# Another order of the attention step on every engine, operand work on GpSimd started by VectorE's progress, and the row maximum in two bf16 terms

### What is the reference?

```python
inner = -einsum(q_hyp[..., :1], k_hyp[..., :1]) + einsum(q_hyp[..., 1:], k_hyp[..., 1:])
dist = arccosh(maximum(-inner, 1.0 + 1e-06))
scores_hyper = -(dist * dist) / curv_k
scores = (1.0 - alpha) * (q @ k.T / sqrt(D)) + alpha * scores_hyper
scores = where(causal, scores, -inf)
y = (softmax(scores) * spike_mask) @ v
```

### What was edited?

GpSimd's operand work is cut in three (`vectors`, `upper`, `lower`), each part started by a signal of VectorE; `vectors` makes the same four products and two copies as before, one step earlier. The maximum is split into two terms: the first is the upper 16 bits of the fp32 value, the second the rounded rest. On VectorE the square of a chunk stands apart from its score, and six floors come ahead of six scores. TensorE attends chunks 2 to 5 in the next step, the exponentials have six buffers in place of four (the two more lie in tiles that are idle at the time), and ScalarE evacuates the last maximum behind its first square roots. `pick` loses its third diagonal, and two instructions that set it up go.

```diff
             group(NG - 1, 1, last=True)
 
+        PD = 6
+
+        def weights_of(b, k):
+
+            u = k % PD
+            if u < 4:
+                return pt[:, u, :].rearrange("p (n q) -> p n q", q=P)
+            home = yatt[:, NT - 8:NT, :] if b < NB - 5 else hs[:, 0:8, :]
+            return home[:, (u - 4) * 4:(u - 3) * 4, :]
+
         def items(prev, work):
 
 
             if prev and work:
-                return [("floor", 0), ("floor", 1), ("mix", 0), ("floor", 2), ("floor", 3), ("mix", 1), ("floor", 4),
-                        ("floor", 5), ("mix", 2), ("mix", 3), ("mix", 4), ("mix", 5)]
+                return [("floor", c) for c in range(NC_)] + [("mix", c) for c in range(NC_)]
             return [("floor" if work else "mix", c) for c in range(NC_)]
 
...
+            def operand(n):
+
+                t, side = divmod(n, 2)
+                given = vec[:, t, 2 * side:2 * side + 2, :, :].unsqueeze(3).broadcast_to([P, 2, H, 2, D])
+                both = stk[:, :, side, t, :, :, :]
+                return both[:, :, :, slots[side][0], :], both[:, :, :, slots[side][1], :], given
+
+            def upper(b):
+
+                pool.wait_ge(tok_step, b * TS + 6)
+                reuse(pool, opd_ok, b * 32)
+                for n in range(4):
+                    high, low, given = operand(n)
+                    nc.gpsimd.tensor_scalar(high, given, 1.0, 0.0, ALU.mult, ALU.add).then_inc(tok_step, 1)
+                pool.wait_ge(tok_step, b * TS + 10)
+
+            def lower(b, first, end):
+
+                for n in range(first, end):
+                    high, low, given = operand(n)
+                    last = nc.gpsimd.tensor_tensor(low, given, high, ALU.subtract)
+                    last.then_inc(tok_ok if n == 3 else tok_step, 1)
+                if end == 4:
+                    pool.wait_ge(tok_step, b * TS + 13)
+                    pool.wait_ge(tok_ok, b + 1)
 
             def factors(b, par, first):
...
-            MS = 4
-
             def split_max(b, par, c):
 
                 tt, rows, quads = CHUNKS[c]
                 nh = 2 * len(quads)
                 u = c % 2
-                k0 = (b * NC_ + c) * MS
                 pool.wait_ge(sc_ok, b * NC_ + c + 1)
                 m = mxs[:, par, tt * H:(tt + 1) * H].rearrange("p (g r) -> p r g", r=4)
                 m = m[:, rows[0]:rows[0] + 2, quads[0]:quads[0] + len(quads)]
-                term = [mterm[:, u, i * nh:(i + 1) * nh].rearrange("p (r g) -> p r g", r=2) for i in range(3)]
-                rest = [mrest[:, u, i, 0:nh].rearrange("p (r g) -> p r g", r=2) for i in range(2)]
+                top = mxs[:, par, tt * H:(tt + 1) * H].bitcast(BF16).rearrange("p (g r b) -> p b r g", r=4, b=2)[:, 1]
+                top = top[:, rows[0]:rows[0] + 2, quads[0]:quads[0] + len(quads)]
+                term = [mterm[:, u, i * nh:(i + 1) * nh].rearrange("p (r g) -> p r g", r=2) for i in range(2)]
                 reuse(pool, mt_ps, b * NC_ + c - 1)
                 pool.sem_inc(seen)
-                nc.gpsimd.tensor_copy(term[0], m).then_inc(mt_step, 1)
-                pool.wait_ge(mt_step, k0 + 1)
-                nc.gpsimd.tensor_tensor(rest[0], m, term[0], ALU.subtract).then_inc(mt_step, 1)
-                pool.wait_ge(mt_step, k0 + 2)
-                pool.sem_inc(seen)
-                nc.gpsimd.tensor_copy(term[1], rest[0]).then_inc(mt_step, 1)
-                pool.wait_ge(mt_step, k0 + 3)
-                nc.gpsimd.tensor_tensor(rest[1], rest[0], term[1], ALU.subtract).then_inc(mt_step, 1)
-                pool.wait_ge(mt_step, k0 + 4)
-                pool.sem_inc(seen)
-                nc.gpsimd.tensor_copy(term[2], rest[1]).then_inc(mt_ok, 1)
+                nc.gpsimd.tensor_copy(term[0], top).then_inc(mt_ok, 1)
+                nc.gpsimd.tensor_tensor(term[1], m, top, ALU.subtract).then_inc(mt_ok, 1)
 
             def add_roots(s, par, c):
                 pool.wait_ge(s_ok, s * NC_ + c + 1)
                 nc.gpsimd.tensor_tensor(za[:, par, c, :], za[:, par, c, :], zb[:, c, :], ALU.add).then_inc(zp_ok, 1)
 
             def step(s, par, has_prev=True, has_two=True, work=True, build=True):
-                if has_prev and not has_two:
-                    pool.wait_ge(fac_ok, 2)
+
+                b, bpar = s - 1, 1 - par
                 if work:
                     factors(s, par, not has_prev)
-                if build and has_prev:
-                    tokens(s + 1)
-                for c in range(NC_):
...
+                    return
+                if build:
+                    pool.wait_ge(x_ok, b * NC_ + 1)
+                    upper(s + 1)
+                    pool.wait_ge(x_ok, b * NC_ + 2)
+                    lower(s + 1, 0, 3)
+                split_max(b, bpar, 0)
+                if build:
+                    pool.wait_ge(z_ok, s * ZV + 1)
+                    lower(s + 1, 3, 4)
+                split_max(b, bpar, 1)
+                if work:
+                    add_roots(s, par, 4)
+                split_max(b, bpar, 2)
+                if work:
+                    add_roots(s, par, 5)
+                split_max(b, bpar, 3)
+                if work:
+                    pool.wait_ge(z_ok, (s + 1) * ZV)
+                    values(s, par, False)
+                split_max(b, bpar, 4)
+                if s + 2 < NB:
+                    pool.wait_ge(x_ok, (b + 1) * NC_)
+                    vectors(s + 2)
+                split_max(b, bpar, 5)
+
+            for b in range(2):
+                vectors(b)
+                upper(b)
+                lower(b, 0, 4)
...
 
                 nh = 2 * len(CHUNKS[c][2])
-                pe.wait_ge(mt_ok, b * NC_ + c + 1)
+                pe.wait_ge(mt_ok, (b * NC_ + c) * 2 + 2)
                 reuse(pe, mr_ok, b * NC_ + c)
-                nc.tensor.transpose(mxt[0:3 * nh, c % 2, :], mterm[:, c % 2, 0:3 * nh],
+                nc.tensor.transpose(mxt[0:2 * nh, c % 2, :], mterm[:, c % 2, 0:2 * nh],
                                     identb[:, :]).then_inc(mt_ps, 1)
...
                 if has_prev and work:
                     prod(2)
                     prod(3)
+                    if has_two:
+                        turn(a, par, 5)
+                        attend(a, par, 2)
                     prod(4)
                     prod(5)
+                    if has_two:
+                        attend(a, par, 3)
                     prod(6)
-                    if has_two:
-                        turn(a, par, 5)
                     prod(7)
                     if has_two:
-                        attend(a, par, 3)
-                    for pos in range(8, 10):
-                        prod(pos)
+                        attend(a, par, 4)
+                    prod(8)
                     turn_max(b, bpar, 0)
-                    if has_two:
-                        attend(a, par, 4)
-                    prod(10)
+                    prod(9)
+                    turn(b, bpar, 0)
                     turn_max(b, bpar, 1)
-                    turn(b, bpar, 0)
                     if has_two:
                         attend(a, par, 5)
-                    prod(11)
+                    prod(10)
                     turn(b, bpar, 1)
-                    turn_max(b, bpar, 2)
                     if has_two:
                         untangle(a)
+                    turn_max(b, bpar, 2)
                     attend(b, bpar, 0)
+                    turn(b, bpar, 2)
+                    prod(11)
+                    turn_max(b, bpar, 3)
+                    attend(b, bpar, 1)
+                    turn(b, bpar, 3)
+                    produce(s + 1, 1 - par, build, True, 0, free=(s, users[-2]))
+                    turn_max(b, bpar, 4)
+                    turn(b, bpar, 4)
+                    produce(s + 1, 1 - par, build, True, 1, free=(s, users[-1]))
+                    turn_max(b, bpar, 5)
+                    return
...
-                    reuse(act, pv_ok, b * HALVES + k - 3)
-                    nc.scalar.activation(pt[:, k % 4, :], tra[j][:, :], ACT.Exp).then_inc(exp_ok, 1)
+                    reuse(act, pv_ok, b * HALVES + k - PD + 1)
+                    nc.scalar.activation(weights_of(b, k), tra[j][:, :].rearrange("p (n q) -> p n q", q=P),
+                                         ACT.Exp).then_inc(exp_ok, 1)
 
             def evac_max(b, c):
-                rows = slice(MB, MB + 6 * len(CHUNKS[c][2]))
...
-                        if has_two and c in (0, 5):
-
-                            act.wait_ge(t_ps, (s - 2) * HALVES + (10 if c == 0 else 12))
+                        if has_two:
+                            act.wait_ge(t_ps, (s - 2) * HALVES + 2 * c + 2)
                         act.wait_ge(w_ok, s * NC_ + c + 1)
                         nc.scalar.activation(za[:, par, c, :], zb[:, c, :], ACT.Sqrt,
                                              scale=0.5 / (HS * HS)).then_inc(s1_ok, 1)
                         act.wait_ge(s1_ok, s * NC_ + c + 1)
```

(135 more changed lines are left out.)

8 lines of the change are left out of this document (1 added, 7 removed).

### Where does the old version spend its time?

The page is one execution under the profiler, slowest core; times in us unless marked ns, Lnnn a source line. Parts: engine busy times, 40 slices in busy tenths (PEclk is TensorE's granted clock), DMA queues, the critical chain, the costliest instruction groups (busy, mean ns, idle before and its releaser), DMA issues.

```text
span 993.1 us, 16477 instructions
## 1 busy us (share of the span) xinstructions
PE 652.4 (66%) x5210; PEld 518.4 (52%) x5210; DVE 779.4 (78%) x2356; ACT 591.4 (60%) x868; POOL 563.5 (57%) x969
## 2 busy tenths in 40 slices
PE   2540257887877877977887877879935404866750
PEld 1320035765755755756755756758834304866750
DVE  5798899999999999999999999997657401656661
ACT  3541887787687787787697687785352101443441
POOL 3340366766766667667657667534243277677653
PEclk9885568988988988979978989989975555978885
DMA  8130021121112111112112112104000026344400
GB/s 264 55 68 18 0 35 30 23 43 22 23 28 38 23 30 36 22 22 44 22 23 44 23 22 43 22 2 111 1 1 1 28 107 244 102 134 134 126 19 12
DMA packets 88069, 50.78 MB, mean 51 GB/s; under 512 B 69403, under 2 KB 82078, under 8 KB 87984
## 3 DMA queue, kind: packets, MB, share of 16 engines
q1 hardware_dynamic: 81968, 32.82, 15.0%
q0 software_dynamic: 6016, 16.92, 5.1%
HBM read 21.12 MB, written 12.35 MB: 34 GB/s over the span
## 4 chain that ended last, share of the span: by engine, by line
DVE 40%; PE 23%; issue 12%; POOL 10%; ACT 10%; DMA 2%; DVEq 1%; SPq 0%; POOLq 0%; ACTq 0%
DVE za L1434 12%; PE yps L815 8%; DVE za L1441 7%; DVE zb L1412 5%; PE tra L793 4%; DVE za L1448 4%; POOL rows_d L634 3%; ACT za L1152 3%; POOL out_x L648 3%; PE tra L788 2%; ACT zb L1155 2%; POOL zb L654 2%; PE score L714 1%; ACT pt L1125 1%; POOL var L654 1%
## 5 line engine op out<-in xcount | busy, mean ns | idle before, releaser
L1434 DVE SCALAR_TENSOR_TENSOR za<-za,acb 128x256 f32<-128x256 f32 (+1 forms) x512 | 209.9, 474 | 2.9 <-ACT za L1118 2.9
L815 PE MATMUL yps<-pt,vone 128*72 128x128 f32 x1536 | 195.9, 283 | 0.0
L815 PEld LDWEIGHTS yps<-pt,vone 128*72 128x72 f32 x1536 | 178.3, 149 | 6.0 <-issue 3.2
L734 PE MATMUL score<-opd 32*128 32x128 f16 (+1 forms) x1024 | 86.6, 272 | 143.2 <-DVE mxs L1441 85.2
L1441 DVE CUSTOM_DVE_ANT_0 za<-score,za 128x256 f32<-128x256 f32 (+1 forms) x512 | 150.1, 353 | 21.8 <-DVE za L1434 20.1
L553 POOL CAST mterm<-mxs 128x4 bf16<-128x4 f32 (+1 forms) x96 | 49.2, 513 | 167.4 <-DVE mxs L1441 158.2
L793 PE MATMUL tra<-ident,za 128*128 128x128 f32 x768 | 135.8, 307 | 0.0
L734 PEld LDWEIGHTS score<-opd 32*128 32x128 f16 x1024 | 31.5, 97 | 196.2 <-DVE mxs L1441 98.1
L1125 ACT ACTIVATE pt<-tra 128x512 f32<-128x512 f32 x192 | 106.1, 595 | 19.3 <-PE tra L793 17.0
L1412 DVE TENSOR_SCALAR zb<-score 128x1024 f32<-128x1024 f32 x96 | 113.2, 1217 | 5.1 <-PE score L734 5.1
L793 PEld LDWEIGHTS tra<-ident,za 128*128 128x128 f32 x768 | 104.0, 161 | 3.0
(11 more groups left out here) (213 smaller groups left out, 1252.2 us busy)
## 6 DMA issues: line engine op xcount, KB each, us to landing
rows_d<-za SPq DMA_DIRECT2D x1, 5280.0 KB, 21.3
za<-rows_d SPq DMA_DIRECT2D x10, 528.0 KB, 3.9
za<-in_w,zb POOLq DMA_INDIRECT x40, 3.9
out_x<-zb,za POOLq DMA_INDIRECT x40, 2.3
xin<-in_x SPq DMA_DIRECT2D x1, 512.0 KB, 4.7
opd<-stk SPq DMA_TRANSPOSE x32, 4.3
rows_d<-big,zb POOLq DMA_INDIRECT x32, 2.4
big<-in_wo SPq DMA_DIRECT2D x1, 256.0 KB
```

The costliest lines, as they stand in the source:

```text
L734: last = nc.tensor.matmul(bank2[:, col:col + width], opd[32 * r:32 * r + 32, par, kind, 0, tt, g, :], opd[32 * r:32 * r + 32, par, kind, 1 ...
L815: last = nc.tensor.matmul(yps[0:YW, col:col + P], vflat[:, par, t, first:first + YW], pt[:, k % 4, n * P:(n + 1) * P], start=(k == 0 and n ...
L1434: last = V.scalar_tensor_tensor(v, v, acb[:, par, tt * H + h:tt * H + h + 1], v, ALU.mult, ALU.mult)
```

### How long did it take before?

| | before |
|---|---|
| time, median of 3 runs | 996.2 us |
| profiled execution | 994.85 us, span 993.1 us |
| mean granted TensorE clock | 0.816 |
| DVE (VectorE) busy | 779.4 us, 78% of the span |
| PE (TensorE) matmuls busy | 652.4 us, 66% |
| ACT (ScalarE) busy | 591.4 us, 60% |
| POOL (GpSimd) busy | 563.5 us, 57% |

### What was expected?

The prediction took VectorE to bound the steady steps. From 996 us it took 43 us of gains and added 21 us of waits that VectorE gets back, giving 974 us, 8 times in 10 between 957 and 1003.

### What happened to the run time?

The edit cost 1.6% of the run time.

The changed kernel took 1011.8 us (median of 4 runs, 1010.9 to 1013.0); the kernel before, beside it, took 995.6 us. The ratio is 1.0161, with a 95% interval of 1.0142 to 1.0181: slower by 16.3 us. The spans of the profiled executions differ by as much, 1009.7 against 993.1 us.

The account below looks back on a forecast made before the run.

Parts of the forecast that it names:

- The bound: Steady steps: VectorE bounds the kernel, busy 34.65 us of a 36 us step; TensorE 29.8, ScalarE 28.1, GpSimd 24.1.
- The operand work taken off the squares of the first two chunks: VectorE's squares of 128 columns: GpSimd's operand work moves beside floors, giving back 1.65 us per step.
- Each score's wait for its own square: VectorE's scores: each waits 0.21 us for its square; six such waits go, 1.2 us per step.
- The sums, some beside GpSimd's own additions, are only moved.: VectorE's sums of roots: the new order only moves them; no gain or loss was counted.
- is off VectorE's path: GpSimd's two-term maximum: five dependent instructions become two independent ones, off VectorE's path; no time was counted.
- Waits of VectorE: VectorE in steady steps: waits for TensorE and ScalarE take back 1.4 us per step, 21 us.
- The way to the other side: Loop from score 4 to mix 0: 37 us, VectorE idle 4 us a step, about 1011 us; slower overall had 0.19.
- the two terms themselves: VectorE's gains from operand work moved off squares and from scores' waits removed: 2.85 us per step, 43 us.

### Why was the prediction wrong?

Predicted were 974 us (957 to 1003) and a gain; measured were 1011.8 us and a loss of 16.3 us. The main cause is that GpSimd's two additions of roots, 2.6 us each, came to lie beside VectorE's squares of 256 columns: with the maximum in two terms and VectorE in its new order, those squares took 60.7 us more in total. (Of VectorE's four kinds of work, the floor reads TensorE's product from PSUM, the score reads one from PSUM and the squared chunk from SBUF, and the square and the sum of roots have both inputs in SBUF.)

**The bound.** That VectorE's sequence of squares, scores, floors and sums sets the steady steps was right: it is busy 36.3 of 38.1 us in a step of the changed kernel, and what came to and went from it accounts for the outcome within some 6 us.

**The operand work taken off the squares of the first two chunks, put at 1.65 us in each of 15 steps, 25 us.** Right, and a little low: those squares fell from 102.5 to 72.4 us in total, 30.1 us. With GpSimd's subtractions alone held back, in the old order, the kernel was 1.4% faster than before (981.8 us).

**Each score's wait for its own square, put at 0.21 us six times a step, 18 us.** Right: 20.1 us of such waits fell to 1.5.

**"The sums, some beside GpSimd's own additions, are only moved."** This is the step that failed, with its neighbour, that the two-term maximum "is off VectorE's path". Before, GpSimd's additions of roots followed five dependent small instructions, began 2.7 and 3.4 us behind the end of a score, just as VectorE's square ended, and ran beside the next score and the start of a sum; the sums together took 97.4 us. In the changed kernel an addition begins 0.8 us behind the score's end, where VectorE's new order has a square of 256 columns, and that square takes 3.77 us in place of 1.66. The sums got 19.8 us shorter and the squares 60.7 us longer, 40.9 us net, which the sum of the prediction didn't hold at all. With the additions started one sum later, so that half of each ran beside a score, the kernel took 987.5 us, 24.3 us less; with them cut to 8 columns, their other sums left out, 977.6 us.

The two parts cannot be blamed one by one. Two terms alone, in the old order, put the same additions on the same squares (170.2 us of them, 107.4 before) and cost 46.6 us. But three terms in the new order took 1014.7 us: the squares fell to 144.4 us, and the waits ahead of the floors rose from 28.7 to 54.6 us. The new orders of VectorE, TensorE and ScalarE and the two further buffers of the exponentials were not put on the kernel before one at a time.

The Trainium skill ("SBUF — State Buffer", section "SBUF: two separate sides") calls the port pair that VectorE and GpSimd share an exclusive lock, held for a whole instruction, which an instruction of VectorE with two SBUF inputs needs while GpSimd reads SBUF. By that rule squares and sums are stopped by an addition, and scores and floors, which have at most one input in SBUF, are not. The trace agrees: an addition of 2.58 us lengthened a square by 2.11 us, and the scores took 92.8 us in total with the additions beside them and 92.6 without.

**Waits of VectorE, put at 1.4 us a step, 21 us.** The mechanism was right, the term too small: 30.4 us of waits came, 23.6 ahead of floors and 6.8 ahead of scores, because TensorE ran the turn of the last chunk and two attends of the older block ahead of the products that VectorE needed. With only the products taken ahead of them the kernel took 994.7 us, 17.2 us less, with no wait left ahead of floors and 21.6 us ahead of the first score of a step.

**The way to the other side.** The prediction's strongest rival was a loop through TensorE and ScalarE that grows from 36 to 37 us, 4 us of idle time a step and 1011 us. That its time was met is luck. Its 36 us came from a window that began inside a step: a step took 37.4 us before and 38.8 us in the changed kernel, so a loop of 37 us would have slowed nothing. And the waits that came are 30.4 us, 2 us a step, half of its 4; the rest of the loss was the longer squares.

With the additions started one sum later and the products taken ahead, both in the changed kernel, it took 969.7 us, 2.5% faster than the kernel before. That this lies near 974 us does not prove the prediction's sum, for in this kernel the squares of 256 columns are still 27.8 us longer than before and the sums 19.7 us shorter. That the gains were sized well is shown by the two terms themselves: 48.7 us measured, 43 predicted. The loss was in what the change put beside what.

### What carries over to other kernels?

When GpSimd and VectorE run side by side, write down for each GpSimd instruction of a microsecond or more which VectorE instruction it will lie beside after the change. Its start follows from the signal that it waits for and from the length of the chain ahead of it. In these kernels it cost nothing beside one with a PSUM input (92.8 against 92.6 us of scores), and most of its length beside one with two SBUF inputs (2.11 of 2.58 us). Short ones did no such harm: a copy and a subtraction of 4 columns beside a square left it at 1.66 us.

A shorter chain on an engine with idle time is not free: it starts the next piece earlier, and a good place that rested on the chain's length is lost. Gate the long piece on a signal of the other engine rather than let a chain of small ones time it. And where one engine's order puts long work of an old block ahead of a product that the bounding engine waits for, count that work from the signal that it waits for itself.

### What did the hardware show that was not expected?

- The loss goes both ways. A copy of 4 or 8 columns on GpSimd takes 0.19 to 0.25 us, but 0.99 us where it begins beside one of VectorE's sums, and it ends with the sum, as here in the changed kernel:

```profile
404.98 1.22 DVE L1474 TENSOR_TENSOR za<-za,zb 128x1024 f32<-128x1024 f32 x1
...
405.26 0.99 POOL L559 COPY mterm<-mxs 128x8 bf16<-128x8 bf16 x1 [2.50 <-DVE mxs L1467]
```

- The same happened in the kernel before, ahead of each addition: the first of the five small instructions was held until VectorE's sum ended, and the other four took as long as the square. So VectorE itself timed the chain, and a chain of two instructions ended inside the square.
- GpSimd's addition takes 2.36 us on average in the kernel before, beside scores and sums, and 2.61 us in the changed kernel, where it begins beside a square; the square loses 2.11 us, eight times what the addition loses.
- The two-term maximum alone took 62.5 us of busy time from GpSimd (563.5 to 501.0 us) and brought, in the old order, no gain but the largest loss of all kernels run, 4.6%.
